# Row tiles for the attention scores: the contraction rows ordered by part instead of by head dimension

## The chip, the cores and the metric

The kernel runs on one core of a Trainium2 chip. The metric is the device time in microseconds. TensorE (PE), VectorE (DVE), ScalarE (ACT), GpSimd (POOL) and SyncE (SP) run side by side and meet through semaphores. Transfers are issued by SP, ACT or POOL and carried out by the core's 16 DMA engines.

## What is computed

Two layers of a transformer with adaptive layer norms. The first layer is latent attention over two sequences (B = 2) of 512 tokens, 16 heads of 16 dimensions, followed by a mixture of 16 gated experts with top 6. The second layer is a gated delta rule and a mixture of 12 experts with top 3. The change lies in the attention of the first layer. Cut to what matters there:

```
q_half = q_lat @ Wq_up.T + bq_up
q = jnp.concatenate([q_half, _apply_rotary(q_half, cos, sin)], -1)
k_half = kv_lat @ Wk_up.T + bk_up
k = jnp.concatenate([k_half, _apply_rotary(k_half, cos, sin)], -1)
v = kv_lat @ Wv_up.T + bv_up
q = q.reshape(bsz, seq, NH, HD).transpose(0, 2, 1, 3)
k = k.reshape(bsz, seq, NH, HD).transpose(0, 2, 1, 3)
```

Then softmax(q k^T / 4) v per head, and the output projection. Heads 0 to 7 come from the plain half, heads 8 to 15 from the rotated half. The kernel computes the scores in split precision: q and k are each written as a high part (HI) and a low rest (LO), and a score is the sum of the three products high by high, high by low and low by high.

## The kernel before

**Parts and scratch.** For each sequence b and each half ("pair") of the heads, the up projections leave the high and the low part of q and of k in SBUF, 128 rows (head and dimension) by 512 tokens each. `parts_out` (SP, L628) writes the four pieces of 256 KB to the DRAM tensor `part_scratch`, indexed [sequence, q or k, pair, part, row, token]. `parts_there` (L635) lets SP wait until a batch of four has landed.

**Row tiles.** From there the pieces come back as row tiles, one `Qt[b][t]` and one `Kt[b][t]` for each sequence b and each group t of four heads (HG = 4). A tile has two blocks of 64 partitions (jb = 0, 1). In each block the first KR = 48 partitions are the contraction rows, 16 dimensions times three parts, and each partition holds two heads (HP) by 512 tokens, 4 KB. Two more rows of the block carry the row maxima (in Q, L649) and ones (in K, L609), so that the second pass subtracts the maximum within the matmul. `k_rows` (L594) and `q_rows` (L600) fill a tile with two transfers per block: one of 32 rows (128 KB) and one of 16 rows (64 KB). `piece_rows` (L575) is the view of the scratch tensor that they read. Its axes are d (16), part (2), and the 1024 values of a row. K reads both parts, then the high one again. Q reads the high part twice through a broadcast, then the low one. Within the 32 rows, the rows thus stand as d0 HI, d0 LO, d1 HI, d1 LO and so on.

**PE's order.** PE runs two passes over the scores. `scores` (L1343) gives scores by query rows, from which DVE takes the maxima (L1982); `scores_t` (L1354) gives the transposed scores with the maximum subtracted, from which ACT takes the exponential (L984). The first pass runs FIRST = 26 matmuls of the first kind ahead, then two per step. There are NG = 8 groups of 16 such matmuls, groups 0 to 3 for the first sequence. A group waits for its row tile (L1348, semaphore `ld_rows_bt`, threshold ROWS_IN = 128, which is eight transfers) before its first score, and for its maxima (L1426, `max_in`) before its second pass.

**SP's order.** All of this stands in one written order on SP (L652 to L680): `parts_out(0, 0)`, wait, K of tile 0 (ACT issues Q of tile 0), wait for tile 0, tile 1, `parts_out(0, 1)`, wait, tile 2, maxima of group 0, tile 3, `parts_out(1, 0)`, wait, tile 4, maxima of group 1, `parts_out(1, 1)`, tile 5, wait, tile 6, maxima of group 2, tile 7, and then the maxima of the remaining groups.

Of the kernel before, what the change touches and what calls it, by code (L numbers as in the profile page):

```python
# [21 lines left out]
F32 = mybir.dt.float32  # L22
# [8 lines left out]
B, S, D = 2, 512, 256  # L31
TOK = B * S
NT = TOK // P
TB = S // P
KD = D // P
NH = 16
HD = D // NH
# [2 lines left out]
Q = P // HG  # L40
HI, LO = 0, 1
PARTS = ((HI, HI), (HI, LO), (LO, HI))
KR = HD * len(PARTS)
HROW = P // 2
HP = HG // 2
DK, DV = 8, 16
# [15 lines left out]
LAST_BANKS = (5, 6, 7, 0)  # L62
LD_WP = 2 + K1 * TOK * D // (P * (6 * P + D + KD * D))
NW = 4
ROWS_IN = 16 * 2 * 4
U_IN = (("ld_rows_10", ROWS_IN), ("ld_rows_11", ROWS_IN), ("ld_rows_12", ROWS_IN), ("parts_out", 16 * 4 * 4))
D_IN = (("ld_rows_13", ROWS_IN), ("ld_x1", 16 * TB // 2), ("ld_cs", 16), ("ld_x0", 16 * TB // 2))
C = 8
NCG = 4
MODC = 5  # L70
Z_IN = (("ld_rows_00", ROWS_IN), ("ld_rows_01", ROWS_IN), ("ld_rows_02", ROWS_IN), ("ld_rows_03", ROWS_IN))
CT = S // NCG
# [67 lines left out]
def program(nc, a, out):  # L140
    with ExitStack() as ctx:
        def sb(name, shape, dt=F32):
            return ctx.enter_context(nc.sbuf_tensor(name, shape, dt))

        s = Sems(lambda name: ctx.enter_context(nc.semaphore(name)))
# [23 lines left out]
        rows = sb("rows", [P, E1])  # L169
# [50 lines left out]
        def rows_tile(name, at):  # L220

            t = nc.alloc_sbuf_tensor_at(name, [P, HP, S], F32R, offset=arena_at + 4 * at)
            return t[:, :, :]
# [4 lines left out]
        def rows_at(b, t):  # L228
            return first_rows + (4 * b + t) * 2 * HP * S if 4 * b + t < 6 else own_rows + (t - 2) * 2 * HP * S

        Qt = [[rows_tile(f"q_rows{b}{t}", rows_at(b, t)) for t in range(4)] for b in range(B)]
        Kt = [[rows_tile(f"k_rows{b}{t}", rows_at(b, t) + HP * S) for t in range(4)] for b in range(B)]
# [41 lines left out]
        end = at[0]  # L274
# [224 lines left out]
        part_dram = nc.dram_tensor("part_scratch", (B, 2, 2, 2, P, S), F32, kind="Internal").ap()  # L499
# [8 lines left out]
        def tile(i):  # L508
            return slice(i * P, (i + 1) * P)
# [53 lines left out]
        def full_sem(name):  # L563
            return s[f"full{slot(name)}"]

        def free_sem(name):
            return s[f"free{slot(name)}"]

        def uses(name):
            return bank_turn[name] // len(SLOTS) + 1  # L570

        def head_rows(x, jb, r, end):
            return x[jb * HROW + r:jb * HROW + end]

        def piece_rows(n, b, t, jb):  # L575

            return part_dram[b, n, t // 2].rearrange("x (t o d j) n -> d x t o (j n)", t=2, j=HP, o=2)[:, :, t % 2, jb]

        def flat(rows):
            return rows.rearrange("p j n -> p (j n)").bitcast(F32)  # L580

        def rows_in(b, t):
            return f"ld_rows_{b}{t}"
# [9 lines left out]

        def k_rows(eng, b, t):  # L594
            for jb in range(2):
                parts = piece_rows(1, b, t, jb)
                eng.dma_start(flat(head_rows(Kt[b][t], jb, 0, 2 * HD)), parts).then_inc(s[rows_in(b, t)], 16)
                eng.dma_start(flat(head_rows(Kt[b][t], jb, 2 * HD, KR)), parts[:, HI]).then_inc(s[rows_in(b, t)], 16)

        def q_rows(eng, b, t):  # L600
            for jb in range(2):
                parts = piece_rows(0, b, t, jb)
                eng.dma_start(flat(head_rows(Qt[b][t], jb, 0, 2 * HD)),
                              parts[:, HI:HI + 1].broadcast_to((HD, 2, HP * S))).then_inc(s[rows_in(b, t)], 16)
                eng.dma_start(flat(head_rows(Qt[b][t], jb, 2 * HD, KR)), parts[:, LO]).then_inc(s[rows_in(b, t)], 16)

        def ones_rows(eng, b, t, name):
            for jb in range(2):
                eng.dma_start(head_rows(Kt[b][t], jb, KR, KR + 2).bitcast(F32), ones_row).then_inc(s[name], 16)  # L609

        @block.sync
        def _(sp):
            def load(name, dst, src):
                sp.dma_start(dst, src).then_inc(s[name], 16)
# [23 lines left out]
            def both_rows(b, t):  # L638
                k_rows(sp, b, t)
                q_rows(sp, b, t)  # L640

            def maxima_in(g):

                sp.wait_ge(free_sem(("maxima", g)), uses(("maxima", g)))
                if g:
                    sp.wait_ge(s["max_in"], 64 * g)
                for jb in range(2):
                    for part in (HI, LO):
                        load("max_in", flat(head_rows(Qt[g // TB][g % TB], jb, KR + part, KR + part + 1)),  # L649
                             max_sb[jb * NH // 2:(jb + 1) * NH // 2, g % 2, part, :].bitcast(F32))  # L650

            parts_out(0, 0)  # L652
            parts_there(0, 0)
            k_rows(sp, 0, 0)
            sp.wait_ge(s[rows_in(0, 0)], ROWS_IN)
            both_rows(0, 1)
            parts_out(0, 1)
            load("ld_g", rows[:, :], a["rows"])
            parts_there(0, 1)
            both_rows(0, 2)  # L660
            maxima_in(0)
            both_rows(0, 3)
            parts_out(1, 0)
            load("ld_g", w_g[:, :, :], a["w_g"])
            load("ld_g", consts[:, :], a["consts"])
            parts_there(1, 0)
            both_rows(1, 0)
            maxima_in(1)
            parts_out(1, 1)
            both_rows(1, 1)  # L670
            parts_there(1, 1)
            both_rows(1, 2)
            maxima_in(2)
            both_rows(1, 3)
            for t in (2, 3):
# [36 lines left out]
            for n, m in enumerate(CHUNKS):  # L712
# [3 lines left out]
                dst, d, name = into[m]  # L716
# [191 lines left out]
        def _(act):  # L908
# [42 lines left out]
            for n in range(2):  # L951
                up_out(0, 2 * n, piece(0, n, 0, HI).bitcast(F32R)).then_inc(s["hi"], 1)
            act.wait_ge(s["parts_out"], 16 * 4)
            q_rows(act, 0, 0)
            def mod_rows_out(layer):
                act.wait_ge(s["mod_mm"], 2 * layer + 2)
# [280 lines left out]
        def _(pe):  # L1237
# [99 lines left out]
            def next_bank(*name):  # L1337

                if uses(name) > 1:
                    pe.wait_ge(free_sem(name), uses(name) - 1)  # L1340
                return bank[slot(name)]

            def scores(n):  # L1343
# [3 lines left out]
                if n % (HG * TB) == 0:  # L1347
                    pe.wait_ge(s[rows_in(b, t)], ROWS_IN)  # L1348
                to = next_bank("scores", n)
                pe.matmul(to, head_rows(Qt[b][t], jb, 0, KR)[:, jj, tile(qt)],  # L1350
                          head_rows(Kt[b][t], jb, 0, KR)[:, jj, :], start=True, stop=True)\
                    .then_inc(full_sem(("scores", n)), 1)
# [1449 lines left out]
```

## Time and profile before

| | |
|---|---|
| median of 3 runs | 838.71 us (835.02 to 839.69) |
| the profiled execution | 835.02 us, its span 832.7 us |
| mean granted TensorE clock | 0.959 |
| PE busy | 766.6 us, 92% of the span |
| the attention phase, first scores to last second-pass matmul | 29.8 to 155.7 us |

The span reaches from the first to the last instruction. The row tiles are filled between 22.5 and about 86 us; the first and second pass of the scores run from 29.8 to 155.7 us. In rows of the timeline, "SPq" and "ACTq" mark transfers that SP or ACT issues; their time is the time to issue, not the time of the transfer. The time from issue to landing stands in the list of DMA issues.

### The profile page before, as it was taken

What the parts mean: (1) busy time and instruction counts of PE and PEld (TensorE: products, weight loads), DVE (VectorE), ACT (ScalarE), POOL (GpSimd) and SP (SyncE); (2) the same over time, 40 slices, a digit from 0 to 9 for tenths busy, and PEclk for the clock granted to TensorE, in tenths of its full rate; (3) what the DMA queues carried; (4) which work ended last, traced back from release to release, by engine and by line L of the source; (5) the groups of instructions that cost most, each with busy time, mean ns of one, the idle gap of its engine ahead of it and who ended that gap; (6) DMA issues with size and microseconds to landing.
All of it is one profiled execution on the core that took longest, in us unless ns stands there. A gap on an engine that the chain in (4) does not pass through costs nothing. (4 is left out here: it accounts for less than half of the span.)

```text
span 832.7 us, 11616 instructions
## 1 busy us (share of the span) xinstructions
PE 766.6 (92%) x4022; PEld 564.5 (68%) x4034; DVE 537.1 (64%) x1304; ACT 262.3 (31%) x417; POOL 212.6 (26%) x202
## 2 busy tenths in 40 slices
PE   8998998999999999999999498999875999999995
PEld 4333333367788888887545387777752899999995
DVE  5676886177655554554799999999578353434345
ACT  2434676444343434333473212121230100000000
POOL 4610000022232323231002000777001254444321
PEclk9976999999999999999999899999998999999997
DMA  7554111001111111122031504400013899999972
GB/s 236 160 161 148 60 40 41 1 20 38 39 38 57 41 53 56 38 79 94 1 114 51 214 1 126 102 1 1 1 51 130 305 351 341 333 343 353 348 250 88
DMA packets 39582, 102.10 MB, mean 123 GB/s; under 512 B 6224, under 2 KB 17744, under 8 KB 39280
## 3 DMA queue, kind: packets, MB, share of 16 engines
q1 hardware_dynamic: 35072, 91.50, 32.7%
q0 software_dynamic: 3888, 9.08, 3.0%
q10 hardware_dynamic: 576, 0.92, 0.4%
q8 instruction: 27, 0.44, 0.2%
q14 instruction: 19, 0.16, 0.1%
HBM read 83.99 MB, written 17.43 MB: 122 GB/s over the span
## 5 line engine op out<-in xcount | busy, mean ns | idle before, releaser
L1491 PE MATMUL psum<-xr,wr 128*128 128x512 f32 x600 | 147.0, 395 | 1.4 <-DVE arena L2136 1.0
L1491 PEld LDWEIGHTS psum<-xr,wr 128*128 128x128 f32 x600 | 114.3, 191 | 26.4 <-issue 2.4
L828 POOL TENSOR_TENSOR wr<-ring,wr 128x512 fp32r<-128x512 f32 (+1 forms) x50 | 54.7, 1113 | 258.2 <-ACT wr L1012 148.4
L1982 DVE TENSOR_REDUCE small<-psum 128x1 f32<-128x512 f32 x128 | 80.3, 682 | 19.3 <-PE psum L1350 19.2
L1807 PEld LDWEIGHTS psum<-arena 128*128 128x128 f32 x700 | 83.5, 192 | 3.4 <-issue 1.7
L1807 PE MATMUL psum<-arena 128*128 128x128 f32 x700 | 84.0, 275 | 1.1 <-ACT arena L1216 1.1
L1817 PE MATMUL psum<-arena 128*128 128x256 f32 x350 | 81.3, 379 | 0.0
L2599 DVE TENSOR_SCALAR arena<-psum,arena 128x256 f32<-128x256 f32 x35 | 16.9, 484 | 94.0 <-PE psum L1817 94.0
L1502 PE MATMUL psum<-hr,wr 128*128 128x512 f32 x300 | 76.6, 391 | 0.9 <-DVE hr L2071 0.9
L984 ACT ACTIVATE arena<-psum 128x1024 f32<-128x1024 f32 x64 | 62.9, 1022 | 45.9 <-PE psum L1359 45.6
L2099 DVE TENSOR_TENSOR hid<-hid,psum 128x512 f32<-128x512 f32 x50 | 34.4, 688 | 57.0 <-ACT hid L1018 56.8
L1817 PEld LDWEIGHTS psum<-arena 128*128 128x128 f32 x350 | 63.8, 190 | 7.2
L1502 PEld LDWEIGHTS psum<-hr,wr 128*128 128x128 f32 x300 | 56.2, 188 | 13.1 <-issue 1.3
L1216 ACT ACTIVATE arena<-psum 128x256 f32<-128x256 f32 x35 | 13.4, 384 | 153.9 <-PE psum L1796 153.9
L2071 DVE TENSOR_TENSOR hr<-hid,hr 128x512 fp32r<-128x512 f32 x50 | 35.0, 700 | 34.0 <-ACT hr L1025 33.8
L1025 ACT ACTIVATE hr<-hid 128x512 fp32r<-128x512 f32 x50 | 31.6, 632 | 78.5 <-DVE hid L2122 68.5
L883 POOL DMA_INDIRECT arena<-h_scratch,arena x35 | 36.3, 1036 | 69.9 <-DVE arena L2572 59.6
L1350 PE MATMUL psum<-k_rows,q_rows 48*128 48x512 f32 x128 | 50.9, 503 | 1.9 <-DMA q_rows<-part_scratch 0.9
L889 POOL DMA_INDIRECT z_scratch<-arena x32 | 31.7, 990 | 81.7 <-DVE arena L2599 81.7
L2631 DVE TENSOR_SCALAR arena<-psum,arena 128x128 f32<-128x128 f32 x175 | 48.3, 342 | 4.2 <-PE psum L1807 4.2
L1359 PE MATMUL psum<-q_rows,k_rows 50*128 50x512 f32 x128 | 44.3, 480 | 2.9 <-DMA q_rows<-max_sb 2.5
L1018 ACT ACTIVATE hid<-psum 128x512 f32<-128x512 f32 x50 | 29.9, 597 | 43.3 <-PE psum L1491 43.3
(390 smaller groups left out, 1202.0 us busy)
## 6 DMA issues: line engine op xcount, KB each, us to landing
arena<-in_w1u SPq DMA_DIRECT2D x35, 642.5 KB, 5.7
arena<-in_w1d SPq DMA_DIRECT2D x35, 640.0 KB, 5.2
ring<-in_w SPq DMA_DIRECT2D x25, 384.0 KB, 3.0
part_scratch<-arena SPq DMA_DIRECT2D x16, 256.0 KB, 2.5
z_scratch<-w_a SPq DMA_DIRECT2D x4, 768.0 KB, 7.2
arena<-z_scratch SPq DMA_DIRECT2D x8, 384.0 KB, 6.4
k_rows<-part_scratch SPq DMA_DIRECT2D x16, 128.0 KB, 2.7
qkv_scratch<-arena SPq DMA_DIRECT2D x4, 512.0 KB, 3.0
```

The lines of the kernel that those rows point to most:

```text
L828: pool.tensor_tensor(wr0[:, k, LO, part], ring0[:, k, part], wr0[:, k, HI, part], ALU.subtract).then_inc(s["w0_lo"], 1)
L883: pool.indirect_dma_start(xg[:, r % NXG, :], None, h_dram, bass.IndirectOffsetOnAxis(ap=tok_i[:, r:r + 1], axis=0))\
L984: act.activation(pexp[:, lo:lo + 2, :], psum[:, 2 + p % 2 * 2:4 + p % 2 * 2, :], ACT.Exp, scale=HD ** -0.5).then_inc(s["exp"], 1)
L1350: pe.matmul(to, head_rows(Qt[b][t], jb, 0, KR)[:, jj, tile(qt)], head_rows(Kt[b][t], jb, 0, KR)[:, jj, :], start=True, stop=True)\
L1359: ins = pe.matmul(bank[2 + 2 * pair + jb][:, :], head_rows(Kt[b][t], jb, 0, KR + 2)[:, pair, tile(kt)], head_rows(Qt[b][t], jb, 0, KR + 2) ...
L1491: ins = pe.matmul(bank[2 * b + m][:, :], wr0[:, k, w, lo:lo + P], xr[:, x, f, half(b)], start=(f == 0 and (w, x) == PARTS[0]), stop=(f == ...
L1502: ins = pe.matmul(bank[4 + 2 * m + b][:, :], wr0[:, k, w, lo:lo + P], hr[:, b, x, :], start=(first and (w, x) == PARTS[0]), stop=(last and ...
L1807: ins = pe.matmul(bank[2 + r % 2 * 3 + k // 2][:, tile(k % 2)], wup1[:, r % NW, lo:lo + P], xgT[:, r % 2, f, :], start=(f == 0), stop=(f = ...
L1817: ins = pe.matmul(bank[1][:, 0:D], hact[:, r % 2, tile(k)], wdn1[:, r % NW, k * D:(k + 1) * D], start=(k == 0), stop=(k == NC1 - 1))
L1982: dve.tensor_reduce(own[:, at:at + 1], full("scores", n), AX, ALU.max, negate=True).then_inc(free_sem(("scores", n)), 1)
L2071: dve.tensor_tensor(hr[:, b, LO, :], hid[:, 2 + b, :], hr[:, b, HI, :], ALU.subtract).then_inc(s[f"{name}_lo"], 1)
L2631: ins = dve.tensor_scalar(hact[:, r % 2, tile(k)], bank[2 + r % 2 * 3 + k // 2][:, tile(k % 2)], bias, 0.0, ALU.add, ALU.max)
```

## The change

The contraction rows are ordered part by part: 16 rows of one part, then 16 of the next. `KP` and `QP` name the part of each block of 16 rows in K and in Q, `KRUN` and `QRUN` the runs of blocks that one transfer takes. K takes HI and LO in one transfer and HI in a second; Q takes HI in a first and HI and LO in a second. The view of the scratch tensor now has the part as its first axis and d as its second. The helper `flat` is written out where it was used, and the table PARTS stays for other loops.

```diff
+KP = (HI, LO, HI)
+QP = (HI, HI, LO)
+KRUN = ((0, 2), (2, 3))
+QRUN = ((0, 1), (1, 3))
+KR = HD * len(KP)
...
-ROWS_IN = 16 * 2 * 4
+ROWS_IN = 16 * 2 * (len(KRUN) + len(QRUN))
...
-        def piece_rows(n, b, t, jb):
-
-            return part_dram[b, n, t // 2].rearrange("x (t o d j) n -> d x t o (j n)", t=2, j=HP, o=2)[:, :, t % 2, jb]
-
-        def flat(rows):
-            return rows.rearrange("p j n -> p (j n)").bitcast(F32)
+        def piece_rows(n, b, t, r, end, jb):
+
+            part = (QP, KP)[n][r]
+            rows = part_dram[b, n, t // 2, part:part + end - r].rearrange("x (t o d j) n -> x d t o (j n)", t=2, j=HP, o=2)
+            return rows[:, :, t % 2, jb]
...
         def k_rows(eng, b, t):
             for jb in range(2):
-                parts = piece_rows(1, b, t, jb)
-                eng.dma_start(flat(head_rows(Kt[b][t], jb, 0, 2 * HD)), parts).then_inc(s[rows_in(b, t)], 16)
-                eng.dma_start(flat(head_rows(Kt[b][t], jb, 2 * HD, KR)), parts[:, HI]).then_inc(s[rows_in(b, t)], 16)
+                for r, end in KRUN:
+                    eng.dma_start(head_rows(Kt[b][t], jb, r * HD, end * HD).rearrange("p j n -> p (j n)").bitcast(F32),
+                                  piece_rows(1, b, t, r, end, jb)).then_inc(s[rows_in(b, t)], 16)
 
         def q_rows(eng, b, t):
             for jb in range(2):
-                parts = piece_rows(0, b, t, jb)
-                eng.dma_start(flat(head_rows(Qt[b][t], jb, 0, 2 * HD)),
-                              parts[:, HI:HI + 1].broadcast_to((HD, 2, HP * S))).then_inc(s[rows_in(b, t)], 16)
-                eng.dma_start(flat(head_rows(Qt[b][t], jb, 2 * HD, KR)), parts[:, LO]).then_inc(s[rows_in(b, t)], 16)
+                for r, end in QRUN:
+                    eng.dma_start(head_rows(Qt[b][t], jb, r * HD, end * HD).rearrange("p j n -> p (j n)").bitcast(F32),
+                                  piece_rows(0, b, t, r, end, jb)).then_inc(s[rows_in(b, t)], 16)
```

In the order of instructions this exchanges the two Q transfers of a block. On SP, tile 1 (the second tile that is filled, `q_rows_50` and `k_rows_58`) stood before as follows; the sizes are those of the destination, partitions first:

```order
L597 DMA k_rows_58<-part_scratch 32x1x1024
L598 DMA k_rows_58<-part_scratch 16x1024
L603 DMA q_rows_50<-part_scratch 32x1x1024
L605 DMA q_rows_50<-part_scratch 16x1024
L603 DMA q_rows_50<-part_scratch 32x1x1024
L605 DMA q_rows_50<-part_scratch 16x1024
L614 DMA part_scratch<-arena 128x512 x4
```

and stands there now:

```order
L600 DMA k_rows_58<-part_scratch 32x1x1024
L600 DMA k_rows_58<-part_scratch 16x1024
L606 DMA q_rows_50<-part_scratch 16x1024
L606 DMA q_rows_50<-part_scratch 32x1x1024
L606 DMA q_rows_50<-part_scratch 16x1024
L606 DMA q_rows_50<-part_scratch 32x1x1024
L616 DMA part_scratch<-arena 128x512 x4
```

K keeps its order, Q's pair is exchanged, and what follows on SP is the same. Nothing else moves on any engine; the destinations have the same sizes, and the two axes of the source that the diff exchanges are not visible in these rows.

## Rows read from the trace of the kernel before

**Rows 1.** The page: busy engines, DMA in 40 slices, packets in all, by queue.

```profile
PE 766.6 (92%) x4022; PEld 564.5 (68%) x4034; DVE 537.1 (64%) x1304; ACT 262.3 (31%) x417; POOL 212.6 (26%) x202
...
DMA  7554111001111111122031504400013899999972
...
DMA packets 39582, 102.10 MB, mean 123 GB/s; under 512 B 6224, under 2 KB 17744, under 8 KB 39280
...
q1 hardware_dynamic: 35072, 91.50, 32.7%
...
q10 hardware_dynamic: 576, 0.92, 0.4%
```

**Rows 2.** Busy time by stage, one row per group of heads; columns in its first line.

```profile
core 0: us, PE busy (x) PEld busy (x) DVE busy (x) ACT busy (x) POOL busy (x), PEclk, DMA share, GB/s
48.40:65.60 17.20, 15.00 (x57) 5.33 (x57) 10.55 (x19) 8.90 (x10) 2.50 (x2) 0.57 0.53 167
65.60:81.30 15.70, 15.66 (x66) 5.62 (x66) 9.46 (x18) 7.55 (x8) 0.00 (x0) 0.60 0.55 171
81.30:93.70 12.40, 11.71 (x73) 4.60 (x69) 10.96 (x21) 8.46 (x9) 0.00 (x0) 1.00 0.21 60
...
106.20:118.60 12.40, 11.56 (x77) 5.40 (x77) 10.60 (x21) 7.85 (x9) 0.00 (x0) 1.00 0.19 63
```

**Rows 3.** Waits of PE from 24 to 67 us: total, times, longest.

```profile
PE psum L1359 <- DMA q_rows<-max_sb: 2.5, 2, 2.0
PE psum L1350 <- DMA q_rows<-part_scratch: 0.9, 1, 0.9
```

**Rows 4.** Waits of SP from 20 to 95 us, same columns.

```profile
SPq L597 <- DMA part_scratch<-arena: 4.9, 3, 2.1
SPq L597 <- DMA q_rows<-part_scratch: 4.8, 1, 4.8
```

**Rows 5.** Timeline: start, duration, engine, line, operation, count, idle time before.

```profile
22.52 0.63 SPq L597 DMA_DIRECT2D k_rows<-part_scratch  x1
22.52 0.63 ACTq L603 DMA_DIRECT2D q_rows<-part_scratch  x1
...
24.66 0.61 ACTq L605 DMA_DIRECT2D q_rows<-part_scratch  x1
...
29.83 0.50 PE L1350 MATMUL psum<-k_rows,q_rows 48*128 48x512 f32 x2 [0.93 <-DMA q_rows<-part_scratch]
...
48.48 0.47 PE L1359 MATMUL psum<-q_rows,k_rows 50*128 50x512 f32 x1 [0.50 <-DMA q_rows<-max_sb]
...
65.61 0.79 PE L1359 MATMUL psum<-q_rows,k_rows 50*128 50x512 f32 x1 [1.96 <-DMA q_rows<-max_sb]
...
81.30 0.50 PE L1359 MATMUL psum<-q_rows,k_rows 50*128 50x512 f32 x1
...
93.73 0.50 PE L1359 MATMUL psum<-q_rows,k_rows 50*128 50x512 f32 x1
...
155.73 0.50 PE L1359 MATMUL psum<-q_rows,k_rows 50*128 50x512 f32 x2
```

**Rows 6.** DMA packets from 40 to 45 us, the eight row transfers of tile 2.

```profile
DMA packets 320, 0.79 MB, mean 157 GB/s; under 512 B 128, under 2 KB 128, under 8 KB 320
```

**Rows 7.** DMA packets from 85.5 to 88.5 (ones) and 91 to 93.9 us (maxima).

```profile
DMA packets 16, 0.03 MB, mean 11 GB/s; under 512 B 8, under 2 KB 8, under 8 KB 16
...
DMA packets 64, 0.02 MB, mean 6 GB/s; under 512 B 32, under 2 KB 64, under 8 KB 64
```

**Rows 8.** Rates: stage 700 to 720; slices of 22 to 30; queue 67 to 77 us.

```profile
700.00:720.00 20.00, 20.00 (x141) 18.89 (x141) 7.45 (x26) 1.92 (x5) 9.10 (x10) 1.00 0.96 340
...
GB/s 41 0 0 0 0 0 0 0 0 143 369 184 430 348 185 307 164 143 82 123 123 164 225 246 184 246 164 62 41 0 0 21 0 61 20 21 0 0 0 0
...
q1 hardware_dynamic: 833, 1.91, 63.5%
```

**Rows 9.** DMA issues: transfers, KB each, median us from issue to landing.

```profile
k_rows<-part_scratch SPq DMA_DIRECT2D x16, 128.0 KB, 2.7
```

More of the change, by code:

```diff
@@ L42 @@
 PARTS = ((HI, HI), (HI, LO), (LO, HI))
-KR = HD * len(PARTS)
+KP = (HI, LO, HI)
[3 more added lines that the diff above has]
+KR = HD * len(KP)
 HROW = P // 2
@@ L648, in maxima_in @@
                     for part in (HI, LO):
-                        load("max_in", flat(head_rows(Qt[g // TB][g % TB], jb, KR + part, KR + part + 1)),
+                        load("max_in", head_rows(Qt[g // TB][g % TB], jb, KR + part, KR + part + 1)
+                             .rearrange("p j n -> p (j n)").bitcast(F32),
                              max_sb[jb * NH // 2:(jb + 1) * NH // 2, g % 2, part, :].bitcast(F32))
```

## The prediction

> **What bounds the kernel now.** I read the page's busy table first: TensorE (PE) is busy 92% of the span and the 16 DMA engines are busy mostly at the start and at the end [rows 1]. The edit touches only transfers of the first attention phase, so the question is what that phase waits for, not what the average says. The stages of the row groups [rows 2] show PE busy 11.6 to 15.7 us of each stage, with DMA at 0.53 to 0.55 while the row tiles are still being filled and at about 0.2 afterwards. A group of four heads takes 12.4 us at the full clock (2.4 GHz) and 15.7 us where half of it (1.2 GHz) was granted.
>
> Next the waits. PE waits for a DMA only three times: 0.93 us for the first rows and 2.5 us in two waits for the maxima rows [rows 3]. SP, which issues almost all of these transfers in one order, waits 4.9 us for the scratch writes and 4.8 us for the first tile [rows 4]. So the transfers are on the path at a few points and are covered elsewhere by PE's work. The timeline gives the dates: first rows issued at 22.52 on SP and ACT, first score matmul 29.83, second score pass (L1359) of group 0 at 48.48, of group 1 at 65.61, of group 2 at 81.30, of group 3 at 93.73, and the last matmul of that pass at 155.73 [rows 5]. After that comes one dependent chain through both layers, so whatever the attention phase loses, the end loses.
>
> **What the edit changes.** Instructions, bytes, semaphore counts and the number of 4 KB rows stay as they are; the contraction rows are only permuted alike in Q and K, so the matmuls have the same shapes. There are 32 transfers of 32 rows (16 of K, 16 of Q). Today their outermost dimension is the head dimension d, 16 long, with the two parts inside (K) or a repeat of two (Q). Afterwards the part is outermost, two long, with 16 rows inside. The 16-row transfers keep their form. In Q the 16-row one now comes first; a tile is awaited only as a whole, all eight transfers, so I cost that swap at nothing, and what hides it is the 32-row one beside it, which lands last either way.
>
> **How many engines does a transfer use?** The trace tells it by its tiny packets. The eight row transfers of one tile leave 320 packets, 192 of them rows and 128 under 512 B: 16 tiny ones each [rows 6]. The four transfers of the ones rows (two rows, so two partitions) leave 16 packets, 8 of them tiny: 2 each. The four maxima transfers (eight pieces of 512 B) leave 64, 32 of them tiny: 8 each [rows 7]. So a tiny packet closes each engine's share, and the number of shares was the length of the outermost dimension longer than one, up to 16. No row shows an outermost 2 with an inner 16, so both readings stay open: the transfer is cut by that dimension (2 engines) or by rows (16). I take the first, because in every row above the count follows the dimension.
> The Trainium skill, "DMA: Bandwidth & Descriptors", section "Why a DMA increments its semaphore by 16 and not by 1", says that the slowest dimension longer than one of both sides decides the count, the largest divisor up to 16, and that on the SP and ACT path the lowest-numbered engines are used. By that rule all 32 transfers would share the same two engines; the tiny packets here agree with its first half, and no run here shows yet which engines are taken.
>
> **Price of a packet.** In a window of the last phase the engines move 340 GB/s at a busy share of 0.96, or 22.1 GB/s per busy engine: 0.185 us for 4 KB. The best slice of the first tile's window reaches 430 GB/s, 26.9 GB/s per engine: 0.152 us [rows 8]. With two engines active the memory is nearly idle, so I take 0.165 us, nearer the fast end. As a heavier case I keep the window of tiles 5 and 6: 1.91 MB at 63.5% of 16 engines for 10 us, 18.8 GB/s, 0.218 us [rows 8].
> The same page of the Trainium skill gives about 27 GiB/s per engine; by that a packet is 0.141 us and the sum below ends at about +25 us instead of +37.7 (an estimate from that figure). Its rate lies above every slice shown here.
>
> **The sum.** Per tile each of the two engines gets 4 x 16 packets of the 32-row transfers and 4 of the 16-row ones: 68 x 0.165 = 11.2 us. Before it was 12 packets, 2.0 us. A transfer of 128 KB lands 2.7 us after issue with two packets per engine (0.33 us), so about 2.35 us is fixed [rows 9]. The scratch writes (256 KB, 128 partitions, all engines) put 16 KB on each engine, 0.66 us, and four of them 2.6 us; they now stand in line behind the rows on the two loaded engines. Following SP's order:
> Tile 0 (K on SP, Q on ACT, both on the same pair): 22.5 + 2.35 + 11.2 = 36.1; first scores 36.1 instead of 29.8. SP waits for it, then issues tile 1: 36.1 + 2.35 + 11.2 = 49.6 (it was needed by the 17th score matmul, 11.4 us after the first, at 47.5). The writes of the second pair: 52.3. SP waits for them (L636), then tile 2: 65.8. The maxima of group 0 are issued behind tile 2, lie behind it on the two engines and land at 66.0: second pass of group 0 starts at 66.0 instead of 48.5, +17.5.
> Tile 3 right behind: 77.3; writes of the next batch with two small loads: 80; SP waits, tile 4: 93.5; maxima of group 1: 93.7. Group 0 would be done at 66.0 + 15.7 = 81.7, so PE waits 12 us and group 1 starts at 93.7 instead of 65.6, +28.1.
> Writes, tile 5 and tile 6 without a wait between: 118.8, maxima of group 2: 119.0. Group 2 starts at 119.0 instead of 81.3: +37.7. From there the only tile left (11.2 us) is no longer than a group (12.4 us), and the remaining groups take what they take now. In one formula: 22.5 + 4 x 2.35 + about 527 packets x 0.165 = 119. With 0.152 it is 112.0 (+31), with 0.185 129.4 (+48), with 0.218 146.8 (+65).
> Issue time stays hidden: eight issues of about 0.6 us [rows 5] take 4.8 us, less than the 11.2 us of data that they queue.
>
> **The clock.** Between 48.4 and 81.3 a mean of 0.57 to 0.60 was granted, 1.2 GHz for most of it, after PE had paused for the first rows and the maxima [rows 2, 3]. With pauses of 10 us and more before groups 1 and 2 I expect a low clock over much of the stretch from 50 to 130 us. Up to group 2 it is free, since the transfers set the pace. From group 2 on each group at 1.2 GHz costs 15.7 instead of 12.4: +3.3 for one, +6.6 for two. I put nothing of it into the value and all of it into the range.
>
> **Result of the sum.** The profiled execution took 835.0 us (its span is 832.7, 2.3 us lie outside it). 835.0 + 37.7 = 872.7. The median of the three runs is 838.7, 3.7 above the profiled one; I take 874 as the value.
>
> **Rivals.**
> (a) The transfer is cut by rows over all 16 engines whatever the order of dimensions. For it: bytes, rows and issue count are the same. Against it: the two-row and eight-piece transfers. Then nothing changes: 835 to 839 us, and the packets stay at 39,582. This is also the case that ends on the other side, at its edge: with each part read as one run of 64 KB, transfers could land somewhat sooner. The price has a cap, the waits of PE for DMA, 0.9 + 2.5 us [rows 3], so 831 to 835 at best; it decides only where no engine gets more than two packets. I give no change 0.10, and faster 0.02.
> (b) Two engines per transfer, but each transfer takes another pair. Then a transfer lands after 2.35 + 16 x 0.165 = 5.0 us instead of 2.7 and nothing piles up. The first tile's last Q transfer is issued at 24.66 and would land about 29.7, when it is awaited today; each later stop of SP grows by at most 2.3 us, beneath PE's work except for group 0's maxima: 835 to 842. Against it: in the trace 16-engine transfers say nothing on which engines a short one takes. Chance 0.05.
> (c) Two fixed engines with packets at 0.218 us or slower, as when they were read in bursts here: 835 + 65 = 900 us. Against it: with two engines active there is little to contend with. Chance 0.07.
> The forecast itself, two fixed engines at 0.152 to 0.185 us with or without a slower clock (+31 to +55): 0.76.
>
> **Numbers.** Slower by over 0.5% (4 us, about what a measurement of this kernel can tell from no change): 0.76 + 0.07 and most of (b), together 0.86. Within 0.5%: 0.12. Faster: 0.02. The range has to hold the forecast with its bounds (866 to 890), and a part of (c) and of still cheaper packets: 858 to 900.
>
> **What would show it.** The packet count falls by 32 x 14 = 448 to about 39,134, with q1 at 34,652 and q10 at 548: right for two engines, wrong if unchanged. The 128 KB row transfers land after some 5 to 13 us instead of 2.7, the later ones of a tile last. The first scores start near 36; PE waits for q_rows<-max_sb grow to 10 us or more before each of groups 0 (in part), 1 and 2; DMA share in this stretch falls to about 0.1 to 0.2 while its length grows. SP's wait for part_scratch<-arena grows from 4.9 to over 20 us. Group 3 starts near 131. After the attention phase all stages have their old lengths. I would be wrong if landings stay at 2.7 us, if the second pass starts near 48 as before, or if the loss is spread over the later phases.

## The result and the profile after

| | before | after |
|---|---|---|
| median, us | 838.0 (835.0 to 839.7, 4 runs) | 880.5 (875.7 to 884.2, 4 runs) |
| profiled execution, us | 835.0, span 832.7 | 881.5, span 879.2 |
| mean granted TensorE clock in that span | 0.959 | 0.926 |

The changed kernel is slower: time after over time before is 1.051, with a 95% interval of 1.044 to 1.057, or 42.5 us between the medians. Four rounds stand behind each median here, so the median of before is 0.7 us below that of the three runs shown ahead of the prediction.

The page of the changed kernel, in the lines that answer to [rows 1]:

```profile
span 879.2 us, 11628 instructions
...
PE 780.0 (89%) x4034; PEld 569.9 (65%) x4034; DVE 537.1 (61%) x1304; ACT 262.4 (30%) x417; POOL 212.8 (24%) x202
...
DMA  6222311010011111111303150430001799999973
...
DMA packets 39134, 102.10 MB, mean 116 GB/s; under 512 B 5776, under 2 KB 17296, under 8 KB 38832
...
q1 hardware_dynamic: 34652, 91.50, 30.5%
...
q10 hardware_dynamic: 548, 0.92, 0.3%
...
L1362 PE MATMUL psum<-q_rows,k_rows 50*128 50x512 f32 x128 | 47.9, 510 | 32.6 <-DMA q_rows<-max_sb 32.6
...
L1353 PE MATMUL psum<-k_rows,q_rows 48*128 48x512 f32 x128 | 54.9, 550 | 8.3 <-DMA q_rows<-part_scratch 7.5
```

The packet counts are the forecast ones to the last packet: 39,134 in all, 34,652 on q1 (SP) and 548 on q10 (ACT). So each of the 32 transfers of 32 rows is cut into two shares. L1353 and L1362 are the two score matmuls that were L1350 and L1359; before the second of them PE now waits 32.6 us for the maxima rows, where it was 2.5 us [rows 3].

The timeline of the changed kernel (start, duration, engine, line, operation, count, idle time before and its releaser):

```profile
24.66 0.79 SPq L600 DMA_DIRECT2D k_rows<-part_scratch  x1
...
38.41 0.80 PE L1353 MATMUL psum<-k_rows,q_rows 48*128 48x512 f32 x2 [7.54 <-DMA q_rows<-part_scratch]
...
54.55 2.14 SPq L600 DMA_DIRECT2D k_rows<-part_scratch  x4
...
70.51 0.76 PE L1362 MATMUL psum<-q_rows,k_rows 50*128 50x512 f32 x1 [9.26 <-DMA q_rows<-max_sb]
...
82.73 2.14 SPq L600 DMA_DIRECT2D k_rows<-part_scratch  x4
...
98.10 0.79 PE L1362 MATMUL psum<-q_rows,k_rows 50*128 50x512 f32 x1 [12.13 <-DMA q_rows<-max_sb]
...
124.31 0.79 PE L1362 MATMUL psum<-q_rows,k_rows 50*128 50x512 f32 x1 [11.23 <-DMA q_rows<-max_sb]
...
140.73 0.62 PE L1362 MATMUL psum<-q_rows,k_rows 50*128 50x512 f32 x2
...
202.12 0.50 PE L1362 MATMUL psum<-q_rows,k_rows 50*128 50x512 f32 x2
```

The rows are the first issue of tile 0, the first scores, the issues of tiles 2 and 4, the second pass of groups 0, 1, 2 and 3, and the end of that pass. One row of [rows 5] needs a second reading here. A group has 16 matmuls of the second pass, and counted by sixteen, the row at 81.30 is still the last step of group 1. In the kernel before, group 2 begins with this row:

```profile
81.87 0.63 PE L1359 MATMUL psum<-q_rows,k_rows 50*128 50x512 f32 x2
```

and group 3 at 94.30 instead of 93.73. Against these dates the changed kernel has moved by 2.1 us (the issue of tile 0), 8.6 (first scores), 22.0, 32.5 and 42.4 (groups 0, 1 and 2) and 46.4 us (group 3 and the end). Up to group 2 the loss grows from stop to stop of SP's order; group 2 itself adds 4.0 us. The 2.1 us ahead of tile 0 arise before the first changed instruction: the mean granted clock from 11 to 18 us was 0.51 in this execution and 1.00 in the one of before.

The waits of SP from 20 to 200 us (total, times, longest) are what [rows 4] showed for before:

```profile
SPq L600 <- DMA part_scratch<-arena: 22.7, 4, 9.1
...
SPq L600 <- DMA q_rows<-part_scratch: 11.2, 1, 11.2
```

The stages of the changed kernel, for core 0; columns as in [rows 2]. The first row is the read of tile 0, the next four are groups 0, 1, 2 and 3, the last is all that follows the pass:

```profile
28.00:36.00 8.00, 2.84 (x15) 1.17 (x12) 0.17 (x1) 1.91 (x4) 2.49 (x2) 0.94 0.14 53
...
70.50:85.90 15.40, 15.36 (x57) 6.02 (x57) 9.42 (x17) 7.87 (x9) 2.50 (x2) 0.50 0.24 84
...
98.10:113.10 15.00, 14.89 (x69) 5.47 (x69) 10.02 (x19) 7.54 (x8) 0.00 (x0) 0.71 0.18 65
...
124.30:140.70 16.40, 16.36 (x69) 6.17 (x71) 9.80 (x19) 7.54 (x8) 0.00 (x0) 0.60 0.18 55
140.70:153.10 12.40, 11.72 (x71) 4.57 (x70) 10.97 (x20) 8.46 (x9) 0.00 (x0) 1.00 0.16 44
...
202.70:879.20 676.50, 626.45 (x3337) 509.62 (x3336) 432.75 (x1091) 180.09 (x321) 186.14 (x168) 0.96 0.36 125
```

The rest of the program of before, in the same view:

```profile
156.20:832.70 676.50, 624.08 (x3331) 508.00 (x3337) 432.82 (x1091) 180.09 (x321) 185.99 (x168) 0.97 0.37 125
```

Both last rows are 676.5 us long. The whole loss, 202.7 - 156.2 = 46.5 us, lies ahead of them. The groups themselves take 15.4, 15.0, 16.4 and 12.4 us without the waits ahead of them. Group 2, which has no wait inside, took 12.4 us before (81.87 to 94.30) and takes 16.4 us at a mean clock of 0.60 now.

The DMA view of the changed kernel from 28 to 36 us, while nothing but tile 0 is read, SP's queue (q1) and ACT's (q10) together:

```profile
DMA packets 126, 0.42 MB, mean 53 GB/s; under 512 B 24, under 2 KB 24, under 8 KB 125
...
q1 hardware_dynamic: 72, 0.23, 7.7%
...
q10 hardware_dynamic: 53, 0.19, 6.0%
```

The two shares add up to 13.7% of 16 engines, 2.2 of them, where two busy engines are 12.5%; why it is a little above that the rows do not tell, but it leaves no room for a second pair. So SP's transfers and ACT's sit on the same two engines. The row packets are 126 - 24 tiny ones - 1 other = 101, or 50.5 per engine in 8 us: 0.158 us each.

The semaphore events of the same trace show who waits for these two engines. The rows of tile 2 are complete at 69.42. The maxima of group 0, issued from 59.00 to 61.73, raise their semaphore 36 times: 28 times by 62.84, while the other 8, two for each of the four transfers, come from 69.08 to 70.15. So the shares of the maxima on the other engines landed 6 us earlier, and PE at 70.51 was waiting for those on the two loaded ones.

### The profile page after: what moved, and what is told of

It is laid out like the page before. It is cut to its first block and busy times, and to the rows that moved or that the text cites. A ratio compares the mean times of both kernels' runs of the same rounds, so it can differ in the third digit from the quotient of the medians.

```text
span 879.2 us, 11628 instructions
## 1 busy us (share of the span) xinstructions
PE 780.0 (89%) x4034; PEld 569.9 (65%) x4034; DVE 537.1 (61%) x1304; ACT 262.4 (30%) x417; POOL 212.8 (24%) x202
## 2 busy tenths in 40 slices
DMA packets 39134, 102.10 MB, mean 116 GB/s; under 512 B 5776, under 2 KB 17296, under 8 KB 38832
## 3 DMA queue, kind: packets, MB, share of 16 engines
q1 hardware_dynamic: 34652, 91.50, 30.5%
## 5 line engine op out<-in xcount | busy, mean ns | idle before, releaser
L1820 PE MATMUL psum<-arena 128*128 128x256 f32 x350 | 81.3, 379 | 0.0
L1362 PE MATMUL psum<-q_rows,k_rows 50*128 50x512 f32 x128 | 47.9, 510 | 32.6 <-DMA q_rows<-max_sb 32.6
L1362 PEld LDWEIGHTS psum<-q_rows,k_rows 50*128 50x128 f32 x128 | 23.3, 220 | 64.0 <-DMA q_rows<-max_sb 24.5
L1353 PE MATMUL psum<-k_rows,q_rows 48*128 48x512 f32 x128 | 54.9, 550 | 8.3 <-DMA q_rows<-part_scratch 7.5
L886 POOL DMA_INDIRECT arena<-h_scratch,arena x35 | 36.2, 1034 | 69.2 <-DVE arena L2575 58.9
```

Of the source, the lines that this page charges most:

```text
L886: pool.indirect_dma_start(xg[:, r % NXG, :], None, h_dram, bass.IndirectOffsetOnAxis(ap=tok_i[:, r:r + 1], axis=0))\
L1362: ins = pe.matmul(bank[2 + 2 * pair + jb][:, :], head_rows(Kt[b][t], jb, 0, KR + 2)[:, pair, tile(kt)], head_rows(Qt[b][t], jb, 0, KR + 2) ...
L1820: ins = pe.matmul(bank[1][:, 0:D], hact[:, r % 2, tile(k)], wdn1[:, r % NW, k * D:(k + 1) * D], start=(k == 0), stop=(k == NC1 - 1))
```

## The experiments

The theory: two fixed engines serve every 32-row transfer, the rows of a tile then take 11 us of those two engines, and SP's waits chain the tiles. Rivals: the order of the parts costs something by itself (the swap in Q, or reading part by part); the loss comes from one tile only; it is the clock.

### The swap of Q's two transfers alone

Kernel before, with (lines shortened at the dots):

```
-                eng.dma_start(flat(... 0, 2 * HD)), parts[:, HI:HI + 1].broadcast_to(...)).then_inc(...)
                 eng.dma_start(flat(... 2 * HD, KR)), parts[:, LO]).then_inc(...)
+                eng.dma_start(flat(... 0, 2 * HD)), parts[:, HI:HI + 1].broadcast_to(...)).then_inc(...)
```

> The kernel before, with the two Q transfers of each block exchanged (16 rows first, then 32), all still d outermost. Theory (the loss comes from the number of DMA engines that share a 32-row transfer): no change, 834 to 842 us, 39,582 packets, first scores near 30 us. Rival (the order of the two Q transfers matters): a part of the 42 us appears.

Measured: 835.3 us over ten runs beside 835.4 for the kernel before, ratio 1.000 (0.998 to 1.002), and 39,583 packets. The swap costs nothing, as the prediction had it.

### Three transfers of 16 rows in place of 32 and 16

Changed kernel, with:

```
-KRUN = ((0, 2), (2, 3))
-QRUN = ((0, 1), (1, 3))
+KRUN = ((0, 1), (1, 2), (2, 3))
+QRUN = ((0, 1), (1, 2), (2, 3))
```

> The changed kernel with its rows still part by part, but each part in a transfer of its own (three of 16 rows instead of one of 32 and one of 16), so that no transfer has an outermost dimension of 2. Theory (engine count): the loss of 42 us shrinks to what four more issues per tile cost on SP (12 instead of 8 issues of 0.6 us, 7.2 instead of 4.8 us per tile, exposed where SP's order is on the path): 843 to 850 us, and 39582 + 8 x 64 = 40,094 packets. Rival (part-major rows, or reading a part as one run of 64 KB, is itself slow): stays near 880 us.

Measured: 840.1 us beside 835.4, ratio 1.005 (1.002 to 1.008). That is less of a loss than the 843 to 850 us expected, and the rows say why. The packets on its page, and the issues of Q's rows on SP (line, engine, transfers: shortest/median/longest in ns):

```profile
DMA packets 40095, 102.11 MB, mean 122 GB/s; under 512 B 6736, under 2 KB 18256, under 8 KB 39792
...
L606 SPq DMA_DIRECT2D q_rows<-part_scratch x42: 401/420/533, 32.6 to 88.7; - x42
...
68.58 0.79 PE L1362 MATMUL psum<-q_rows,k_rows 50*128 50x512 f32 x1 [8.38 <-DMA q_rows<-max_sb]
```

The count is 512 above 39,583: 32 transfers of one dimension of 16 more, 16 tiny packets each. An issue takes 0.42 us, so twelve of them take 5.0 us of SP per tile where I had put 0.6 us for each. Every row goes to its place part by part here too, so reading part by part is not what costs: what the changed kernel loses is gone when each transfer has 16 shares again. Cutting the parts apart instead of joining them leaves 4.6 us, with group 1 3.0 us later (68.58) than in [rows 5].

### The new form for some tiles only

Kernel before, with one helper called for the tiles named; `rows_by_part`, left out here, issues a block's transfers in the order and form of the changed kernel. The four experiments below differ in the tuple alone:

```
+        BY_PART = (7,)
+        def by_part(n, b, t, jb, lo, end):
+            return part_dram[b, n, t // 2, lo:end].rearrange("x (t o d j) n -> x d t o (j n)", t=2, j=HP, o=2)[:, :, t % 2, jb]
...
         def k_rows(eng, b, t):
+            if 4 * b + t in BY_PART:
+                return rows_by_part(eng, 1, b, t)
```

**Tile 7 alone**, the last one, which no group waits for long after:

> The kernel before, with only tile 7 (the last one) in the changed form. Theory (transfers pile up on the way of SP's order, and only where something waits): tile 7 lands some 6 us later, in time for its first scores; same as before, 834 to 842 us, packets 39582 - 56 = 39,526. Rival (each slow tile costs its own 5 to 6 us, wherever it is): 843 to 845 us.

Measured: 838.4 beside 835.4, ratio 1.004 (1.001 to 1.007). That is inside the range expected and below the rival's 843 to 845, but it is not quite nothing: the interval just excludes 1. In its timeline, and in the stage behind it:

```profile
65.85 0.79 PE L1377 MATMUL psum<-q_rows,k_rows 50*128 50x512 f32 x1 [6.70 <-DMA q_rows<-max_sb]
...
88.34 3.12 SPq L632 DMA_DIRECT2D q_rows<-max_sb  x4
...
95.90 0.49 PE L1377 MATMUL psum<-q_rows,k_rows 50*128 50x512 f32 x1 [3.00 <-DMA q_rows<-max_sb]
...
97.00:112.00 15.00, 14.89 (x69) 5.97 (x61) 10.23 (x20) 7.96 (x9) 0.00 (x0) 0.66 0.17 54
```

The rows of tile 7 themselves are in nobody's way, but the maxima of group 3 are issued behind them and have shares on the same engines: by the semaphore events 28 of 36 have landed at 92.6, the rows are complete at 94.0, and the last 8 come from 94.6 to 95.9. PE waits 3.0 us for them and is then granted 0.66 in the mean from 97 to 112 us. I had left this small transfer behind the last tile out of the sum. The first row shows one more thing. Group 0 ran at the full clock in this run and was done early, yet group 1 starts at 65.85, as in [rows 5], after a wait of 6.7 us: SP's order sets that date, not PE. That led to the last three experiments.

**Sequence 1 alone**, `BY_PART = (4, 5, 6, 7)`:

> The kernel before, with tiles 4 to 7 (the second sequence) in the changed form, tiles 0 to 3 as before. Theory: first scores and group 0 as before (near 30 and 48 us), maxima of group 1 behind tile 4 (near 72 instead of 65.6) and those of group 2 behind tiles 5 and 6 (near 96 instead of 81): +14.5 us, up to +18 with a low clock in group 2: 852 to 857 us; packets 39,358. Rival (each slow tile costs the same): half of the loss, +21, 859 us.

Measured: 854.5 beside 835.4, ratio 1.022 (1.018 to 1.027), and 39,358 packets. Groups 1 and 2 in its timeline:

```profile
72.79 0.79 PE L1377 MATMUL psum<-q_rows,k_rows 50*128 50x512 f32 x1 [12.75 <-DMA q_rows<-max_sb]
...
98.09 0.79 PE L1377 MATMUL psum<-q_rows,k_rows 50*128 50x512 f32 x1 [8.72 <-DMA q_rows<-max_sb]
```

The dates expected were 72 and 96. Tile 0 was issued 0.8 us later in this execution than in [rows 5].

**Tile 0 alone**, the tile that both SP and ACT fetch, `BY_PART = (0,)`:

> The kernel before, with only tile 0 in the changed form. Its eight transfers are issued on SP and ACT together. Theory (both queues use the same two engines): 68 packets in a row on each, tile 0 lands 13.2 us after the first issue instead of 7.3, first scores 5.9 us later, and all later dates by the same: +5.5 to +6 us, up to +9 if the clock then stays low longer: 843 to 848 us; 39,526 packets. Rival (each queue or transfer has its own pair of engines): 34 packets or fewer per engine, landing after about 7.9 us, +0.6 us: 838 to 840 us.

Measured: 844.0 beside 836.0, ratio 1.011 (1.006 to 1.016). The first scores, and the stage 26 to 34 us:

```profile
36.22 0.80 PE L1368 MATMUL psum<-k_rows,q_rows 48*128 48x512 f32 x2 [7.58 <-DMA q_rows<-part_scratch]
...
26.00:34.00 8.00, 2.48 (x13) 1.00 (x11) 0.18 (x1) 1.68 (x4) 2.49 (x2) 0.98 0.13 53
```

The first scores come at 36.2 us, 13.9 us after the first issue at 22.31; the prediction had 36.1 and 13.6. A DMA share of 0.13 is 2.1 engines while both queues hold rows of this tile. If each transfer took another pair, the share would be higher and the first scores near 30, so rival (b) falls. "All later dates by the same" does not hold: the first scores are 6.4 us later than in [rows 5], but group 0 starts 8.3 us later, at 56.80, after a wait of only 0.5 us for its maxima. The granted clock was 0.50 from 34.0 to 40.5 us in this run and 1.00 in the kernel before. Here PE's own work sets the date of group 0, so a low clock costs time ahead of group 2 too; in the changed kernel the transfers covered it.

**Sequence 0 alone**, `BY_PART = (0, 1, 2, 3)`:

> The kernel before, with tiles 0 to 3 in the changed form and tiles 4 to 7 as before. Theory: group 0's second pass starts near 67 instead of 48.5, group 1's near 88 instead of 65.6, group 2's near 103.5 instead of 81.3: +22 us, +25 with a low clock in group 2: 859 to 864 us; 39,358 packets. With the other half alone this adds up to the 42 us of the whole change. Rival (each slow tile costs the same): +21.

Measured: 858.4 beside 836.0, ratio 1.025 (1.022 to 1.029), 0.6 us below the range expected. Group 0 starts late, and group 1 as well, although tile 4, issued right ahead of its maxima, has the old form:

```profile
72.41 0.76 PE L1377 MATMUL psum<-q_rows,k_rows 50*128 50x512 f32 x1 [8.41 <-DMA q_rows<-max_sb]
...
93.56 0.79 PE L1377 MATMUL psum<-q_rows,k_rows 50*128 50x512 f32 x1 [7.10 <-DMA q_rows<-max_sb]
```

The dates expected were 67 and 88, so both groups are more than 5 us later than I had them, although the median time is not. Of that, 3.8 us lie ahead of everything changed: tile 0 was issued at 26.36 in this execution, which with 861.1 us was also the slowest of its four. The time agreed better than the dates.

The halves add up: 19.0 us for sequence 1 and 22.3 for sequence 0 are 41.4, beside 42.5 for the whole edit. A loss that depended on one tile alone would not.

### PE kept at work in the waits

Changed kernel, with matmuls on unused data ahead of the wait for the maxima:

```
                     if p == 0:
+                        if g < 3:
+                            if g:
+                                pe.wait_ge(s["exp"], 2 * TB * g)
+                            warm(24, 2)
                         pe.wait_ge(s["max_in"], 64 * (g + 1))
```

> The changed kernel with 24 more idle matmuls on PE ahead of the maxima wait of groups 0, 1 and 2, where PE stands still for 9 to 12 us. Theory (the transfers set the pace up to group 2, the low clock costs only from there): the granted clock is high in group 2, that group takes 12.4 instead of 15.5 us, waits and landing dates stay: 3 us less than the changed kernel, 876 to 879 us. Rival (clock is no part of the loss): no gain. Rival (the low clock costs in groups 0 and 1 too): 9 us less or more.

Measured: 880.0 beside 836.0, ratio 1.052 (1.048 to 1.056), where the changed kernel had 1.051: nothing gained that can be measured, and the expected 876 to 879 us was missed. The filling was too short. Waits of 2.8, 7.5 and 5.7 us were left, and the clock fell during each of them or within 1.3 us behind it. Its group 2:

```profile
125.40:140.20 14.80, 14.74 (x69) 5.67 (x71) 9.79 (x18) 7.54 (x8) 0.00 (x0) 0.70 0.15 43
```

That is 14.8 us instead of 16.4, at a mean clock of 0.70 instead of 0.60, but the group starts 1.1 us later here, as tile 0 was issued 1.5 us later (26.12). So one group's time did follow the clock, and the medians do not resolve it. What the low clock alone takes of the 42.5 us stays open; the stage of group 2 puts it at 16.4 - 12.4 = 4.0 us in the profiled execution, and no run removes it.

### Eight shares per transfer

Kernel before, each 32-row transfer cut in two along the head dimension (shown for K; Q alike, and ROWS_IN counts six transfers instead of four):

```
-                eng.dma_start(flat(head_rows(Kt[b][t], jb, 0, 2 * HD)), parts).then_inc(s[rows_in(b, t)], 16)
+                for n in range(2):
+                    eng.dma_start(flat(head_rows(Kt[b][t], jb, n * HD, (n + 1) * HD)),
+                                  parts[n * HD // 2:(n + 1) * HD // 2]).then_inc(s[rows_in(b, t)], 16)
```

> The kernel before, d outermost and parts inside, but each 32-row transfer cut into two of 16 rows with 8 head dimensions each: outermost 8 in the source, 16 in the destination. Theory (an engine's share per step of the common outermost dimension): 8 tiny packets per such transfer, so 39,582 packets in all as 16 x 2 now are 8 x 4; 20 packets per engine and tile instead of 12, still hidden; time as with the three transfers of 16 rows each, within 3 us, as both have 12 issues per tile. Rival (rows are spread over 16 engines wherever there are 16 of them): 40,094 packets.

Measured: 853.2 beside 836.0, ratio 1.021 (1.017 to 1.026). The packets are as expected, 39,583: two transfers with 8 tiny packets each in place of one with 16. So the rule holds at 2, 8 and 16. The time misses by far. The issues on SP (shortest/median/longest in ns), first of this kernel:

```profile
L598 SPq DMA_DIRECT2D k_rows<-part_scratch x32: 643/657/837, 22.2 to 98.8; - x32
...
L600 SPq DMA_DIRECT2D k_rows<-part_scratch x16: 333/438/612, 23.8 to 99.5; - x16
```

and the same of the kernel before:

```profile
L597 SPq DMA_DIRECT2D k_rows<-part_scratch x16: 543/552/631, 22.5 to 80.7; - x16
```

The waits of SP in this kernel from 20 to 110 us (total, times, longest); in [rows 4] they were 4.9 and 4.8 us:

```profile
SPq L598 <- DMA part_scratch<-arena: 5.0, 3, 2.1
SPq L598 <- DMA q_rows<-part_scratch: 5.0, 1, 5.0
```

An issue of 16 rows in this form takes 0.66 us, longer than one of 32 rows before (0.55). Four K and four Q issues of this kind and four plain ones make 7.0 to 7.4 us of SP per tile, where it was 4.8. I had priced them like plain 16-row issues. The time is spent in issuing, not in waiting for landings: SP reaches the maxima of group 2 at 93.41 instead of 76.67, 16.7 us later, while its waits for DMA up to there have grown by 0.3 us in all. Slower landings on eight engines would have shown in those waits.

### Maxima ahead of the tiles that nobody waits for yet

Kernel before, on SP only the order changed:

```
+            maxima_in(1)
             parts_there(1, 0)
             both_rows(1, 0)
-            maxima_in(1)
...
-            both_rows(1, 2)
             maxima_in(2)
+            both_rows(1, 2)
+            maxima_in(3)
             both_rows(1, 3)
...
             for g in range(3, NG):
-                maxima_in(g)
+                if g > 3:
+                    maxima_in(g)
```

> The kernel before (d outermost, 16 engines) with SP's order changed: the maxima of group 1 are issued ahead of tile 4, those of group 2 ahead of tile 6, those of group 3 ahead of tile 7. Theory (SP's order sets the date of group 1, and a tile ahead of the maxima holds it up although it is not needed for another group): group 1's second pass starts up to 2 us earlier at a low clock and up to 6 us earlier at a full one: 830 to 836 us against 836. Rival (PE and DVE set the date, the maxima are issued when they are made): no change.

Measured: 832.3 us over ten runs beside 836.1, ratio 0.996 (0.994 to 0.998). It is 3.7 us faster than the kernel before. Groups 1, 2 and 3, and the stages of groups 0 and 2:

```profile
59.78 0.50 PE L1361 MATMUL psum<-q_rows,k_rows 50*128 50x512 f32 x1 [0.94 <-DMA q_rows<-max_sb]
...
75.11 0.79 PE L1361 MATMUL psum<-q_rows,k_rows 50*128 50x512 f32 x1 [3.33 <-DMA q_rows<-max_sb]
...
90.31 0.49 PE L1361 MATMUL psum<-q_rows,k_rows 50*128 50x512 f32 x1 [0.23 <-DMA q_rows<-max_sb]
...
48.10:59.80 11.70, 10.07 (x59) 3.84 (x59) 10.31 (x19) 8.73 (x10) 2.53 (x2) 1.00 0.53 170
...
75.10:90.30 15.20, 14.94 (x69) 5.49 (x69) 10.20 (x19) 7.73 (x9) 0.00 (x0) 0.70 0.19 54
```

Group 1 starts at 59.8 instead of 65.6. With the old order a group 0 at the full clock won nothing (the 6.7 us of wait in the tile 7 experiment); here it does. Part of it is given back in group 2, which waits 3.3 us and then takes 15.2 us at a mean clock of 0.70, where it took 12.4 at 1.00 before [rows 2].

**The same order in the changed kernel:**

> The changed kernel (part outermost, two engines per 32-row transfer) with the same order on SP. Theory (the loss is the queue on two engines ahead of the maxima, not the tiles themselves, since a tile is needed two groups later): group 1 starts near 86 instead of 98, group 2 near 105 instead of 124, the end comes 10 to 20 us earlier than in the changed kernel: 860 to 870 us; packets 39,134, so the engine count is unchanged. Rival (the tiles' own arrival at their first scores sets the pace): 876 to 882 us as before the edit.

Measured: 873.5 beside 836.1, ratio 1.045 (1.041 to 1.049), 3.5 us above the range expected. The changed kernel had 880.5 beside 838.0. Each against its own kernel before, the loss falls from 42.5 to 37.4 us, so about 5 us are gained, but the intervals of the two ratios overlap. Group 1 starts at 83.91 (expected: 86), but group 2 at 110.42 instead of 105, and group 4, which had no wait in the changed kernel, has one now:

```profile
110.42 0.79 PE L1364 MATMUL psum<-q_rows,k_rows 50*128 50x512 f32 x1 [13.87 <-DMA q_rows<-max_sb]
...
141.72 0.79 PE L1364 MATMUL psum<-q_rows,k_rows 50*128 50x512 f32 x1 [5.06 <-DMA q_rows<-max_sb]
```

The maxima of group 2 still stand behind tile 5, and those of group 4 behind tile 7. A better order moves the small transfers within the queue; the packets that each of the two engines has to move, about 527 by the prediction's count, stay.

**The same order in the kernel before, with four filling matmuls ahead of group 0's wait** (`if g == 0: warm(4, 2)`):

> As the kernel with the maxima first and 16 engines, with four more idle matmuls on PE while it waits for the maxima of group 0 (about 1 us of waiting). Theory (a pause of PE ahead of group 0 goes before the fall of the clock at 51 us): the full clock is granted longer in groups 0 and 1, which then take 12.4 instead of 15.5 us: up to 4 us less than without them, 828 to 836 us. Rival (the clock falls anyway): the same as without them.

Measured: 833.6 beside 836.1, ratio 0.995 (0.993 to 0.998), the same as without them. The clock still fell, from 74.6 to 88.3 us. The premise was not met, though: without the four matmuls the granted clock was already 1.00 from 48 to 59 us, so there was no fall near 51 us for them to prevent, and the run does not decide what a pause ahead of group 0 does.

## Why the prediction was right, and where it missed

The result lies in the range and on the side foretold; the value is 6.5 us too low. Between the profiled executions the miss is larger, 8.7 us (+37.7 forecast, +46.4 measured at the end of the pass), and the steps show where.

**Engines per transfer: right.** The counts 39,134, 34,652 and 548 came out exactly, and the runs with 8 and 16 shares gave theirs within one packet (39,583 and 40,095).

**The same pair for all: right.** Both queues together held 2.2 engines at 53 GB/s, and the run with tile 0 alone put the first scores at 36.2. The trace agrees there with the rule of the Trainium skill, "DMA: Bandwidth & Descriptors", section "Why a DMA increments its semaphore by 16 and not by 1", that such transfers take the lowest-numbered engines, as far as fixed engines go; which two they are no row here tells.

**Price of a packet: right in size.** It was 0.158 us in the window of tile 0. From the semaphore events of the later tiles (35 rows per engine between the end of a tile's second K transfer of 32 rows and that of its last Q transfer) it is 0.157 to 0.167, but 0.178 and 0.176 in tiles 2 and 4. The prediction took 0.165, with 0.152 and 0.185 as bounds. The fixed part of a landing was short instead: tile 0 took 13.7 us, and 68 x 0.158 = 10.7 leaves 3.0, not 2.35. In tiles 0 and 1 a slightly dear packet and a slightly cheap fixed part cancelled, which was luck.

The rate of about 27 GiB/s per engine in the Trainium skill, "DMA: Bandwidth & Descriptors", section "Specifications", gave 0.141 us as an estimate. 4 KB in 0.158 us is 25.9 GB/s, so that price was too cheap by a tenth or more, and its +25 us was farther off.

**The chain, leg by leg.** From the issue of a tile to the event that ends the leg, us:

| leg | forecast | measured |
|---|---|---|
| tile 0 issued to first scores | 13.6 | 13.75 |
| first scores to issue of tile 2 | 16.2 | 16.1 |
| to second pass of group 0 | 13.7 | 16.0 |
| to issue of tile 4 | 14.0 | 12.2 |
| to second pass of group 1 | 13.7 | 15.4 |
| to second pass of group 2 | 25.3 | 26.2 |

They sum to 96.5 against 99.65, so group 2 starts at 124.3 and not at 119.0: 3.2 us from the legs, and 2.1 because tile 0 was issued at 24.66 in this run, ahead of the first changed instruction. The term that was mis-sized is "land at 66.0": a tile and the maxima behind it. The three legs that end with maxima took 2.3, 1.7 and 0.9 us more than the sum. By the semaphore events tiles 0 and 1 were complete 13.7 and 13.6 us after their first issue, as summed (13.55), but tiles 2 and 4 after 14.9 and 14.6, with the dearer packets. The maxima were complete 0.7 us after the rows and not 0.2: on each of the two engines the four small transfers follow each other in steps of 0.19 us. Of the 2.3 us, 1.8 came back in the next leg. Why the packets of tiles 2 and 4 were dearer stays open.

**"The remaining groups take what they take now": failed.** Group 2 took 16.4 us and not 12.4, at a mean clock of 0.60. With the late start this moved group 3 from the forecast 131 to 140.7, and the pass ended 46.4 us late. The text had a low clock in the range alone, at +3.3 us for a group. It belonged in the value: a pause of 11 us stood right ahead of that group in the forecast itself, and the rows of before already showed groups at 0.57 and 0.60 behind pauses of 0.5 and 2 us [rows 2, 3]. The price was short too: the 15.7 us come from reading 81.30 as the start of group 2; counted to 81.87 a group at the low clock took 16.3 us before.

**The sum.** 37.7 + 2.1 (tile 0 issued later) + 3.2 (legs) + 4.0 (group 2) - 0.6 (group 2 of before began at 81.87, not 81.3) = 46.4, as measured at the end of the pass. Between the medians it is 42.5, since the profiled execution of before was the fastest of its four runs and that of after lay 1 us above its median.

**Waits and cover.** 9.3, 12.1 and 11.2 us before groups 0, 1 and 2, near what was said; SP's wait for the scratch writes 22.7 (said: over 20); the DMA share 0.14 to 0.24 (said: 0.1 to 0.2). "Issue time stays hidden" held here, and the swap at nothing held in a run of its own. All stages after the phase have their old length.

**Rivals.** (a), no change, fell with the packet counts. (b), another pair each time, fell with the tile 0 run. (c), packets at 0.218 us, fell with 0.158 to 0.178.

**Open.** What the clock alone takes of the 42.5 us; why the packets of tiles 2 and 4 were dearer; and how much of the 3.7 us of the faster version comes from the order and how much from group 0's clock, which was full in its profiled run.

## What to carry to other kernels

Read the tiny packets before touching the order of a transfer's dimensions. They tell how many engines serve it, and the same bytes in the same number of transfers cost 42.5 us of 838 here because the outermost length went from 16 to 2. Such a loss is made of one queue's packets on its busiest engine, not of the mean DMA share, which looked idle at 0.2. In a queue with a fixed order put small transfers that are awaited soon ahead of bulk ones that are not: the version that did so, with no other edit, was 3.7 us faster.

## What the runs showed of the hardware that I had not expected

- **The time of an issue depends on the form, and on more than that.** On SP a transfer of 16 steps of two rows took 0.55 us to issue, and one of 8 steps of two rows, with half the bytes, 0.66 us. The plain 16-row transfer took 0.42 us in the run with three of 16 and 0.44 in that with eight shares, but 0.58 us in the kernel before, where each follows a transfer of 32 rows; why is not shown. Cutting transfers up for more engines or shorter landings can cost more on SP than it brings.
- **A small transfer over more engines waits for the two loaded ones.** The maxima transfers have eight shares [rows 7]. In the tile 7 run they were issued behind two-share transfers and PE waited 3.0 us for them. In the changed kernel 28 of the 36 semaphore events of group 0's maxima had come by 62.84 us, and the 8 of the two loaded engines only from 69.08 on.
- **A short pause was followed by a long slow stretch.** After 3.0 us of waiting in the tile 7 run the granted clock was 0.66 in the mean of the next 15 us, 1.2 GHz for 10 us of them. Group 3 began 1.6 us later than before in that execution (95.90 against 94.30), and group 4 another 2.7 us later, after 15.2 us instead of 12.4.
